# Output projections with centred weights feed the layer norms of a four-block decoder

**Profile.** One profiled execution on the slowest core, in us unless ns is written; L12 is line 12 of the kernel. 1 busy time (PEld: TensorE's weight loads), 2 busy tenths in 40 slices (PEclk: granted clock), 3 DMA queues, 4 the chain that ended last, 5 costly groups with the idle time before them and its releaser, 6 DMA issues.

```text
span 327.0 us, 7493 instructions; the slowest of 8 cores (325.7 to 327.0 us)
## 1 busy us (share of the span) xinstructions
PE 306.4 (94%) x3040; PEld 247.7 (76%) x3040; DVE 188.0 (57%) x413; ACT 166.4 (51%) x415; POOL 62.8 (19%) x64
## 2 busy tenths in 40 slices
PE   8989999899997999999999889999989999899986
PEld 7658776779976888878787778677769878777675
DVE  3487773236297777876524438975342335887431
ACT  1355778325368676667416213677731122287733
POOL 9074754000300000000008903000100703000000
PEclk9999999999999999999999999999999999999999
DMA  7249960000740000000017960000000772000000
GB/s 145 85 102 270 284 222 2 2 0 2 228 144 0 2 0 1 2 0 1 2 28 234 179 144 1 1 2 3 7 1 2 129 158 57 0 2 3 3 2 6
DMA packets 4566, 20.08 MB, mean 61 GB/s; under 512 B 1877, under 2 KB 2153, under 8 KB 4020
## 3 DMA queue, kind: packets, MB, share of 16 engines
q1 hardware_dynamic: 3392, 18.32, 20.8%
q0 software_dynamic: 832, 1.14, 2.6%
q10 hardware_dynamic: 308, 0.14, 0.2%
HBM read 12.32 MB, written 0.05 MB: 38 GB/s over the span
## 4 chain that ended last, share of the span: by engine, by line
PE 78%; DVE 15%; ACT 5%; issue 2%; DVEq 0%; ACTq 0%
PE PS L566 8%; PE PS L556 8%; PE PS L1167 8%; PE PS L260 8%; DVE mx L696 7%; PE PS L531 6%; PE PS L1149 5%; PE PS L1134 5%; PE PS L269 3%; PE PS L1329 3%; PE PS L334 2%; PE PS L282 2%; DVE mx L1243 2%; PE PS L548 1%; PE PS L890 1%
## 5 line engine op out<-in xcount | busy, mean ns | idle before, releaser
L696 DVE TENSOR_REDUCE mx<-PS 128x1 f32<-128x482 f32 (+2 forms) x114 | 67.7, 644 | 15.2 <-PE PS L531 14.1
L663 ACT ACTIVATE PT<-PS 128x400 f32<-128x400 f32 x144 | 60.2, 514 | 10.3 <-PE PS L556 9.8
L556 PE MATMUL PS<-Qbd,Kcat 128*128 128x400 f32 x144 | 47.1, 376 | 1.6 <-ACT Qbd L655 0.8
L531 PE MATMUL PS<-Kcat,Qbd 128*128 128x482 f32 (+1 forms) x108 | 46.6, 437 | 0.5 <-issue 0.5
L260 PE MATMUL PS<-const 128*128 128x112 f32 x288 | 43.9, 278 | 0.6 <-ACT sK L962 0.6
L260 PEld LDWEIGHTS PS<-const 128*128 128x128 f32 x288 | 39.4, 192 | 2.7 <-issue 1.2
L556 PEld LDWEIGHTS PS<-Qbd,Kcat 128*128 128x128 f32 x144 | 24.8, 181 | 13.5 <-ACT PT L663 8.4
L1243 DVE TENSOR_REDUCE mx<-PS 128x1 f32<-128x482 f32 (+3 forms) x39 | 24.9, 655 | 10.6 <-PE PS L1149 10.6
L1254 DVE TENSOR_TENSOR Pl<-PS,Ph 128x512 fp32r<-128x512 f32 (+4 forms) x39 | 25.8, 663 | 6.5 <-ACT Ph L1210 6.3
L1204 ACT ACTIVATE P<-PS,shift 128x482 f32<-128x482 f32 (+1 forms) x36 | 23.7, 660 | 10.8 <-DVE shift L1250 10.7
L566 PE MATMUL PS<-PT,Vaug 128*32 128x100 f32 (+1 forms) x1152 | 29.1, 251 | 0.0
(11 more groups left out here) (233 smaller groups left out, 499.5 us busy)
## 6 DMA issues: line engine op xcount, KB each, us to landing
Kcat<-kh SPq DMA_DIRECT2D x22, 180.5 KB, 3.8
W<-in_w SPq DMA_DIRECT2D x1, 2944.0 KB, 12.3
wc<-in_w1c SPq DMA_DIRECT2D x1, 2688.0 KB, 19.3
ws<-in_w1s SPq DMA_DIRECT2D x1, 2048.0 KB, 11.7
Kcat<-kl SPq DMA_DIRECT2D x11, 180.5 KB, 3.9
W<-in_w SPq DMA_DIRECT2D x1, 1920.0 KB, 8.9
Kleft<-kh POOLq DMA_DIRECT2D x16, 45.1 KB, 4.2
W<-in_w SPq DMA_DIRECT2D x2, 320.0 KB, 8.1
```

The source lines that it names most:

```text
L531: last = pe.matmul(out, Qbd[:, t // 3, q0:q0 + 128], Kcat[:, t // 3, part], start=True, stop=True)
L556: pe.matmul(PS[0:TC[c], 4 + k % 3, 0:GQ], Kcat[:, g, TO[c]:TO[c] + TC[c]], Qbd[:, g, :], start=True, stop=True).then_inc(sem("st"), 1)
L663: act.activation(PT8[0:TC[c], k % RING, :], PS[0:TC[c], 4 + k % 3, 0:GQ], ACT.Exp, scale=S8)\
L696: dve.tensor_reduce(mx8[:, t, k:k + 1], PS[:, i % 3, 0:cols], AX.X, ALU.max)\
```

**Starting point.**

| what | before |
|---|---|
| time, median of 3 runs | 328.7 us (328.43 to 346.11) |
| the profiled execution | 328.83 us, its slowest core's span 327.0 us |
| TensorE busy, matmuls | 306.4 us, 94% |
| VectorE, ScalarE, GpSimd busy | 57%, 51%, 19% |
| chain that ended last: TensorE, VectorE, ScalarE | 78%, 15%, 5% |
| VectorE's wait before the first reciprocal of the first attention's tail | 3.54 us |
| the query weights, with a second transfer of 320 KB | 8.1 us from issue to landing |

**Reference program.**

```python
x = x + cross8(x, ctx) @ Wo                             # block 0: 16 heads of 8
h = x                                                   # block 1: norms ahead of each part
h = h + self64(LN(h)) @ wo1                             # 16 heads of 64
h = h + cross64(LN(h), ctx) @ wo2
h = h + (lin * gelu(gate)) @ w_ff2                      # lin, gate from LN(h)
x = LN(h + self8(h) @ w_so)                             # block 2: norms behind each part
x = LN(x + cross8(x, ctx) @ w_co)
x = LN(x + relu(relu(x @ w1) @ w2) @ w3)
x = x + self8_causal(LN(x)) @ proj_w                    # block 3: norms ahead
x = x + cross8(LN(x), ctx) @ out_w
x = x + gelu(LN(x) @ mlp1_w) @ mlp2_w
```

**Modification.** Seven of the nine norms (0, 1, 3, 4, 5, 7 and 8) get their centred input straight from the projection. VectorE makes a centred copy of the output weights (each weight row less its mean over the output channels), in gaps listed by `CENTRE_IN_TAIL` and `CENTRE_SUM1`; the copies lie in a new buffer and over the first block's weights. TensorE opens the norm's tile with the centring matrix times xb, and adds the projection with centred weights to it. xb is x with the projection's bias added: ScalarE writes it (`with_bias`), or VectorE keeps it (`residual`). Where x is needed later, the projection with plain weights is computed as well, inside the norm. At the start `WARM_START` goes from 17 to 11, the values' first projection comes a step earlier and two of the others a step later, and two fills in each of three steps are gone. In the diff `...` marks lines left out: more calls of the same helpers, the list of tiles in its new order, and the look-up of weights.

```diff
--- before.py
+++ after.py
...
             return sem(f"tile_taken{TI[name] % 4}"), TI[name] // 4 + 1
 
 
-        LN_X = {0: "proj0", 1: "proj1", 2: "proj2", 3: "proj3", 4: "proj4", 5: "h3", 6: 5, 7: "proj5", 8: "proj6"}
+        LN_X = {2: "proj2", 6: 5}
 
         def x_ready(part):
             return gone(part) if isinstance(part, str) else at("y_ready", part, 1)
 
-        WARM_START = 17
+        WARM_START = 11
         WARM_C, WARM_V, WARM_Y, WARM_QR = 2, 2, 6, 4
 
         def warm(pe, bank, times):
...
 
 
+        CENTRED = {0: (0, 4), 1: (0, 8), 3: (8, 1), 4: (0, 4), 5: (4, 4), 7: (8, 1), 8: (9, 4)}
+        CENTRE_IN_TAIL = {(0, 0): (0,), (0, 2): (1,), (1, 0): (7,), (1, 2): (8,)}
+
+        def centred(k, i):
+            first, _ = CENTRED[k]
+            return wo0[:, 128 * i:128 * i + 128] if k == 0 else W[0][:, 128 * (first + i):128 * (first + i) + 128]
+
+        def centred_all(k):
+            first, count = CENTRED[k]
+            ap = wo0[:, :] if k == 0 else W[0][:, 128 * first:128 * (first + count)]
+            return ap.rearrange("p (i e) -> p i e", e=128)
+
+        def out_weights(k):
+            if k == 1:
...
+            if k in read_before:
+                dve.wait_ge(*tile_full(read_before[k]))
+            dve.wait_ge(*at("w_mean", 0, 1 + list(CENTRED).index(k)))
+            dve.tensor_tensor(centred_all(k), out_weights(k), wmean[:, 0:count].unsqueeze(2).broadcast_to([128, count, 128]), ALU.add)\
+               .then_inc(sem("w_centred"), 1)
...
+            return {0: at("xb_ready", 0, 1), 1: gone("proj0"), 3: at("xb_ready", 0, 2), 4: at("xb_ready", 0, 3),
+                    5: at("xb_ready", 0, 4), 7: at("xb_ready", 0, 5), 8: gone("proj5")}[k]
+
+        def out1_weights(i):
+            return w1("s", "o", 128 * i, 128 * i + 128)
+
+        def ln_open(pe, k):
+
+            pe.wait_ge(*tile_free(f"c{k}"))
+            pe.wait_ge(*xb_ready(k))
+            pe.wait_ge(*centre_done(k))
+            pe.matmul(tile(f"c{k}"), center, xb[:, :], start=True, stop=False, skip_group_check=True)
+
+        def ln_terms(pe, k, rhs, lo, hi):
+            for i in range(lo, hi):
+                last = pe.matmul(tile(f"c{k}"), centred(k, i), rhs[:, i, :], start=False, stop=(i + 1 == CENTRED[k][1]),
...
+
+            if lo == 0:
+                pe.wait_ge(*tile_free(name))
+            for i in range(lo, hi):
+                last = pe.matmul(tile(name), weights(i), rhs[:, i, :], start=(i == 0), stop=(i + 1 == count), skip_group_check=True)
+            if hi == count:
+                last.then_inc(sem("tile_full"), 1)
+
         def ln_pe(pe, k, before=None, warm_v=WARM_V):
-            warm_tile(pe, f"c{k}", WARM_C)
-            pe.wait_ge(*x_ready(LN_X[k]))
-            dense(pe, f"c{k}", [(center, x[:, :])])
+            if k in LN_X:
+                warm_tile(pe, f"c{k}", WARM_C)
+                pe.wait_ge(*x_ready(LN_X[k]))
+                dense(pe, f"c{k}", [(center, x[:, :])])
             if before:
                 before(0)
             warm_tile(pe, f"v{k}", warm_v)
...
 
-        def add_to_x(dve, name, b):
+        def residual(dve, name, b, before):
+
             dve.wait_ge(*tile_full(name))
-            dve.scalar_tensor_tensor(x[:, :], tile(name), bcol(b), x[:, :], ALU.add, ALU.add).then_inc(*taken(name))
+            dve.wait_ge(*before)
+            dve.scalar_tensor_tensor(xb[:, :], tile(name), bcol(b), xb[:, :], ALU.add, ALU.add).then_inc(*taken(name))
+
+        def with_bias(act, b, before):
+
+            act.wait_ge(*before)
+            act.activation(xb[:, :], x[:, :], ACT.Identity, bias=bcol(b)).then_inc(sem("xb_ready"), 1)
 
 
         def prep_pe(pe, n, j):
...
 
-        START = [("k", 0), ("k", 1), ("k", 2), ("r", 3), ("k", 3), ("r", 4), ("r", 5), None, ("v", 0), ("v", 1), ("v", 2)]
+        START = [("k", 0), ("k", 1), ("k", 2), ("r", 3), ("k", 3), ("r", 4), ("r", 5), ("v", 0), None, None, ("v", 1), ("v", 2)]
         START_STEPS = [step for step in START if step]
 
         def start_bank(step):
...
                     warm(pe, 6, 1)
-                if n == 0 and len(START) <= i < END[0] + AHEAD:
-                    warm(pe, 6, 2)
                 if i + 1 - AHEAD in END[:3]:
                     nm_pe(pe, n, END.index(i + 1 - AHEAD))
                 while issued < chunks_after(i + 1):
...
             sums_pe(pe, n, 2)
-            name = ("proj0", "proj4", "proj6")[n]
-            pe.wait_ge(*tile_free(name))
+            ln_open(pe, 4 * n)
             for p, (lo, hi) in enumerate(PIECES):
                 pe.wait_ge(*at("on8", n, p + 1))
-                for g in range(lo, hi):
-                    last = pe.matmul(tile(name), wcol(n, "co", g), O8[:, g, :], start=(g == 0), stop=(g == 3))
-            last.then_inc(sem("tile_full"), 1)
+                ln_terms(pe, 4 * n, O8, lo, hi)
 
 
         NM_AT = [0] + [chunks_after(END[g] + AHEAD - 1) for g in range(1, 3)] + [NM_LAST]
...
                     pv_copy(act, n, COPY_AT[k])
+                if n == 0 and k == 3 * NT + 3:
+                    with_bias(act, "bo0", (sem("x_in"), 16))
                 c = k % NT
                 act.wait_ge(*at("st", n, k + 1))
                 act.wait_ge(*at("pv8", n, k - RING + 1))
...
             for p, (lo, hi) in enumerate(PIECES):
+                for k in CENTRE_IN_TAIL.get((n, p), ()):
+                    centre_sum(dve, k)
+                    centre_sub(dve, k)
                 part = piece_cols(p)
                 dve.wait_ge(*at("sums8", n, p + 1))
                 dve.reciprocal(rec[:, part], PS[:, 3, part]).then_inc(sem("rec8"), 1)
...
             self_pv_pe(pe, 3)
-            pe.wait_ge(*tile_free("proj1"))
             pe.wait_ge(*at("self_norm", 0, 3))
-            for i in range(8):
-                if i % 4 == 0:
-                    if i:
-                        self_turn_pe(pe, 1)
-                        warm(pe, 0, 2)
-                    pe.wait_ge(*at("self_oTc", 0, i // 4 + 1))
-                last = pe.matmul(tile("proj1"), w1("s", "o", 128 * i, 128 * i + 128), sOT[:, i, :], start=(i == 0), stop=(i == 7),
-                                 skip_group_check=True)
-            last.then_inc(sem("tile_full"), 1)
+            ln_open(pe, 1)
+            pe.wait_ge(*at("self_oTc", 0, 1))
+            ln_terms(pe, 1, sOT, 0, 4)
+            self_turn_pe(pe, 1)
+            warm(pe, 0, 2)
+            pe.wait_ge(*at("self_oTc", 0, 2))
+            ln_terms(pe, 1, sOT, 4, 8)
 
         def self_pv_pe(pe, m):
             e = D1
...
             pe.transpose(PS[:, OT8, 0:S], sO[:, 0:128], ident[0:S, 0:S]).then_inc(sem("s8_oT"), 1)
-            name = ("proj3", "proj5")[k]
-            warm_tile(pe, name, 1)
+            ln_open(pe, 4 * k + 3)
+            warm(pe, FILL8, 1)
             pe.wait_ge(*at("s8_oTc", k, 1))
-            dense(pe, name, [(wcol(n, "so"), sOT[:, 0, :])])
+            ln_terms(pe, 4 * k + 3, sOT, 0, 1)
 
         def self8_act(act, n):
             k = n - 1
...
         STEPS1 = range(ON + TURNS)
+        CENTRE_SUM1 = {41: 3, 43: 4, 45: 5}
 
         def heads1(ap):
             return ap.rearrange("p (h q) -> p h q", q=S)
...
         def cross1_pe(pe):
-            warm(pe, 0, WARM_Y)
             pe.wait_ge(*at("y_ready", 1, 1))
             pe.wait_ge(*at("w1c_in", 0, 16))
...
                                  start=True, stop=True)
                 if i % 4 == 3:
                     last.then_inc(sem("q1_full"), 1)
+            project(pe, "proj1", out1_weights, sOT, 5, 8, 8)
             for h in range(H):
                 if h == 0:
                     pe.wait_ge(*at("q1_low", 0, 1))
...
                         dve.tensor_scalar(shift1[0:r, i:i + 1], shift1[0:r, i:i + 1], S64, None, ALU.mult).then_inc(sem("shift1"), 1)
+                if s in CENTRE_SUM1:
+                    centre_sum(dve, CENTRE_SUM1[s])
+                if s - 1 in CENTRE_SUM1:
+                    centre_sub(dve, CENTRE_SUM1[s - 1])
                 for u in late(s, TURN1, TURNS):
                     dve.wait_ge(*at("high1", 0, u + 1))
                     for rows, lo, hi in spans1(u):
...
 
-            ln_pe(pe, 0)
+            def out0(lo, hi):
+                project(pe, "proj0", lambda i: wcol(0, "co", i), O8, lo, hi, 4)
+
+            def out5(lo, hi):
+                project(pe, "proj5", lambda i: wcol(2, "so"), sOT, lo, hi, 1)
+
+            def out6(lo, hi):
+                project(pe, "proj6", lambda i: wcol(2, "co", i), O8, lo, hi, 4)
+
+            ln_pe(pe, 0, lambda j: out0(1, 4) if j else out0(0, 1), 1)
             pe.wait_ge(sem("w1s_in"), 16)
             warm(pe, 0, WARM_Y)
             pe.wait_ge(*at("y_ready", 0, 1))
             self_pe(pe, y)
-            ln_pe(pe, 1)
+            ln_pe(pe, 1, lambda j: project(pe, "proj1", out1_weights, sOT, 2 * j, 5 if j else 2, 8), 0)
             cross1_pe(pe)
             pe.wait_ge(sem("w2_in"), 16)
```

(81 more changed lines are left out.)

**Predicted.** The prediction took the time, where the change acts, to be set by a single chain through TensorE, VectorE and ScalarE. Its sum: 328.7 - 3.7 (norms) - 2.5 (opening) + 0.5 (centring) = 323.0 us, range 319.5 to 327.0.

**After the run.**

| | before | after |
|---|---|---|
| median | 328.78 us | 323.15 us |
| single executions | 328.43 to 328.86 us | 324.84, 321.46, 321.37, 325.5 us |
| spans of the eight cores in the profiled execution | 325.7 to 327.0 us | 316.9 to 323.0 us |

The account below looks back on a forecast made before the run.

Parts of the forecast that it names:

- Norms, forecast 3.7 us net: At the seven changed norms: 6.2 us at most leaves the chain, 3.7 us net after the plain projections still needed.
- 0.88 us leaves each of seven norms: At each changed norm, VectorE's addition with its fill matmuls (0.46 us) and the centring matmul (0.42 us) leave the chain.
- norm 0's extra projections: At norm 0, three more projections (six passes, 0.8 us) push the start of self-attention back by some 0.6 us.
- norm 1's: At norm 1, three projections and the residual stand ahead of the key products, costing about 1.2 us.
- norm 8's: At norm 8, plain projections still needed cost about 0.5 us, much as at norm 0.
- those of norms 3 and 7: At norms 3 and 7, a loss of 0.1 us each.
- VectorE's centring: Centring of weights fits VectorE's idle gaps, but is charged 0.5 us inside the first block's second attention.
- The opening, forecast 2.5 us: At the kernel's start, fewer start-up calls (1.5 us) and missing fills (1.0 us) save 2.5 us.
- Taking six start-up calls away: In the opening, twelve passes worth 2.31 us leave the chain; 1.5 us counted, limited by when the weights land.
- The three fills: In the opening, three fills between the first units, such as one of 0.43 us, go; 1.0 us counted.
- The rival that was named: In the opening and norms, missing fills idle TensorE, its clock falls and the time ends at 331 us; no separate chance.

**Why the prediction came out right in the time and wrong in two steps.**

The forecast was 323.0 us, the time is 323.15 us. The agreement is luck, that of a sum whose errors cancel: core 4, which nothing disturbed, won 8.9 us where 5.7 us were forecast, and the cores that set the time gave some 3 us back through a loss that was not in the sum. No single execution took 323 us: two took 321.4 us and two 324.8 and 325.5 us, and the median lies between them.

**The main cause.** The change shortens two stretches of one chain. With the opening of before put back, the norms' part alone took 324.64 us, 4.1 us less than before. The new opening alone makes undisturbed cores 4 to 5 us shorter, but the median time only 1.3 us (327.42 us). Two things eat up most of the opening's gain. In many executions TensorE of some core stops for 1.4 to 1.95 us, with nothing in the program to wait for, and then runs at the lower clock: 1.95 us of stop and 6.8 us at granted clock 0.50 on the slowest core after, 5.0 us in all. On other cores the clock falls behind a wait of 2.0 us in block 1's second attention, which costs 1.5 us. With the bulk loads of block 1 held back from 24 to 29 us the mean clock of 0.989 that goes with such a stop in the kernel after went from 6 of 64 core executions to 0 of 64, and the median time from 323.15 to 322.1 us; with six fills in a later wait of TensorE besides, it was 321.4 us. The intervals of the ratio to before overlap between the first two (0.9803 to 0.9867 and 0.9778 to 0.9818), so the gain of the hold alone is not shown in the time; that of both edits (0.9757 to 0.9797) is.

**Norms, forecast 3.7 us net: right in mechanism and nearly in size.** It was said that 0.88 us leaves each of seven norms. From the operation just ahead of each norm to its square they brought 0.89, 0.88, 0.88, 0.89, 0.75, 0.87 and 0.88 us. Of the give-backs, norm 0's extra projections were put at 0.6 us and cost 0.4 us; norm 1's at 1.2 us and cost 1.0 us up to the second attention; norm 8's at 0.5 us, and the lead fell by 0.3 us from its square to the last addition (324.12 us before, 315.73 us after); those of norms 3 and 7, put at 0.1 us each, do not show. The sum counted 3.2 us for the norms and VectorE's work together; with the opening of before put back they brought 4.1 us. On core 4 they brought 3.9 us from the first exponentials to the last addition; another 0.5 us of its 8.9 us lies in the store of the result (2.91 us from the last addition to the end before, 2.42 us after), which the change does not touch.

**VectorE's centring, forecast 0.5 us: 0.2 us.** In the tail of the first attention it fits its gap with 0.59 us to spare; in block 1's second attention the lead over before falls from 4.96 to 4.76 us.

**The opening, forecast 2.5 us: 4.5 us, the first step that missed.** Taking six start-up calls away was worth 1.8 us to the query projection, 1.5 us were forecast: as was said, the landing of the weights limits it. The three fills were put at 1.0 us and are 1.3 us. The term that was left out is the move of the first value projection: 0.89 us of matmuls on the chain went into a gap in which TensorE waits for VectorE. The diff showed the move and the forecast did not price it. The rest, some 0.5 us, is idle time of TensorE before its first score tile, which the chain of before had and that of after has not.

**No term for the spread over cores, the second step that missed.** Both kernels were treated as eight equal cores, which before was true (325.7 to 327.0 us). The rival that was named had the clock falling for want of fills in the opening and the norms, with 331 us. There it did not fall: TensorE waits 0.60 us for the weights before 10.35 us on core 4, and 1.31 us for the context on core 7, with the clock at full, and all norms of the undisturbed cores run at full clock. It fell behind two other pauses of TensorE.

The Trainium skill (Runtime: NRT & Kernel Launch, Instruction fetch mechanics) states that each engine's instructions are refilled in 16 KB blocks of 256 instructions over a DMA queue of its own while it executes, and that this is mostly hidden. The block's size agrees with the 16384 bytes of these pieces, and its count with the 251 records; hidden it was not on those four cores, where TensorE stopped for 1.4 to 1.95 us. The profile does not name the engine that a piece is for, so that these are TensorE's rests on the two places and the steady 2.2 to 2.7 us. Not shown is why the first piece is late on one core and not on the next with the same program. The long stops went away when the loads were held back, which points at them, but with the loads held the first piece still came as late as 30.9 us on a core whose queues were empty, and no row tells when a piece was asked for.

On the clock, the Trainium skill (TensorE: Matmul & The Clock Gate, What's actually happening) states two levels, 1.2 and 2.4 GHz, set by how busy TensorE has been. The rows agree: 1.00 and 0.50 are the only levels held, the lower follows the stops of 1.42 and 1.95 us on cores 0 and 3, and on core 6 it follows TensorE's wait of 2.02 us for exponentials in block 1's second attention, but not on the other cores with the same wait. That wait is as long before the change, with a fall of the clock behind it on two cores, and with the opening of before put back it is on all eight cores with no fall. Why it falls on some is open. By the square of norm 2 a fall there cost 1.1 to 1.2 us before and 1.5 us after the change.

**What to carry to other kernels.**

A linear step behind a linear step (projection, then centring) can be folded into the weights when an engine has idle time to do it: the whole hand-over between them, here 0.88 us, leaves the chain, and work that is still needed can go into the shadow of what follows. When a chain is shortened, look at every core and at what streams beside it: moving TensorE forward by 4.5 us, and the bulk loads by only 2.4 us, gave back some 3 us of 8.9 us in the time, and one wait ahead of the loads together with fills in a later wait won part of it back. A time that agrees with a forecast does not confirm its terms; compare place by place.

**What was not expected of the hardware.**

- Beside a bulk load of 5.3 MB (254 GB/s in the mean from 22 to 32 us on core 3) an instruction piece started 9 us later than on other cores (33.3 against 24 us), and TensorE then stopped for 1.4 to 1.95 us.
- A stop or wait of TensorE of about 2 us was followed by the lower clock on some cores and not on others: 6.8 us of it behind three of the four long stops, 3.4 us behind the fourth and behind the wait.
- VectorE pauses for 0.40 us at 199.78 us on core 4 in block 2's attention, at a place where before it went on within 0.05 us; the pause accounts for the lead's fall from 5.64 to 5.29 us. It is no chance: all eight cores have it in each of the five kernels with the new norms, and none in the two without. So it is a price of the norms' part that the forecast did not have. No run tells its reason. The line in core 4's timeline of the kernel after:

```profile
199.78 0.17 DVE L806 CAST nmrow<-nm 128x3 fp32r<-128x3 f32 x1 [0.40 <-DVE nm L801]
```
